# Attention row maxima transposed by VectorE, and fp32 products of 128 rows issued as four 32-column tiles

**Trace summary.** One profiled execution on the slowest core, in us unless ns is written; L12 is line 12 of the kernel. 1 busy time (PEld: TensorE's weight loads), 2 busy tenths in 40 slices (PEclk: granted clock), 3 DMA queues, 4 the chain that ended last, 5 costly groups with the idle time before them and its releaser, 6 DMA issues.

```text
span 245.8 us, 6577 instructions
## 1 busy us (share of the span) xinstructions
PE 235.0 (96%) x2436; PEld 151.4 (62%) x2436; DVE 209.6 (85%) x524; ACT 187.5 (76%) x407; POOL 78.8 (32%) x126
## 2 busy tenths in 40 slices
PE   7999999999999999999999999999999999999923
PEld 3686855666766455476766666576667666675512
DVE  3589999999999999999999999999998776853044
ACT  3483988858989868698884777987789978899810
POOL 7597747744390120127010012401004120242010
PEclk9999999999999999999999999999999999999985
DMA  6400000000000001000000000000000000000000
GB/s 167 132 1 3 4 4 3 3 0 5 0 7 1 0 3 43 3 0 4 4 0 23 25 3 0 4 4 0 25 1 3 5 0 25 0 3 5 21 0 21
DMA packets 5742, 3.42 MB, mean 14 GB/s; under 512 B 488, under 2 KB 5552, under 8 KB 5712
## 3 DMA queue, kind: packets, MB, share of 16 engines
q1 hardware_dynamic: 5136, 2.56, 3.6%
q10 hardware_dynamic: 576, 0.46, 0.6%
HBM read 1.84 MB, written 1.05 MB: 12 GB/s over the span
## 4 chain that ended last, share of the span: by engine, by line
PE 88%; DVE 8%; issue 1%; ACT 1%; POOLq 0%; POOL 0%; DVEq 0%
PE ctx_ps L1087 27%; PE ps L1063 19%; PE ps L1049 19%; DVE part_max L844 4%; PE ps L1107 3%; PE ps L1070 3%; PE ps L1147 3%; PE ps L1179 2%; PE ctx_ps L1095 2%; PE ps L1161 2%; PE ps L1168 2%; PE ps L1154 2%; PE ps L1174 2%; PE ps L1141 2%; DVE result L1004 1%
## 5 line engine op out<-in xcount | busy, mean ns | idle before, releaser
L844 DVE TENSOR_REDUCE part_max<-ps 128x1 f32<-128x512 f32 (+3 forms) x288 | 170.3, 652 | 7.1 <-PE ps L1063 5.3
L745 ACT ACTIVATE probs<-ps 128x512 f32<-128x512 f32 x208 | 103.9, 600 | 17.6 <-PE ps L1049 16.9
L1063 PE MATMUL ps<-k_stack,q_stack 48*128 48x512 f32 (+3 forms) x320 | 92.1, 411 | 0.0
L1049 PE MATMUL ps<-q_stack,k_stack 50*128 50x256 f32 (+3 forms) x512 | 90.2, 321 | 0.2 <-ACT probs L745 0.2
L1087 PE MATMUL ctx_ps<-probs,v_aug 128*32 128x256 f32 (+3 forms) x1024 | 73.8, 399 | 0.0
L1049 PEld LDWEIGHTS ps<-q_stack,k_stack 50*128 50x128 f32 x512 | 60.4, 185 | 16.8 <-DVE part_max L844 5.9
L1063 PEld LDWEIGHTS ps<-k_stack,q_stack 48*128 48x128 f32 x320 | 49.0, 185 | 24.6 <-DVE part_max L844 11.1
L715 POOL TENSOR_SCALAR_AFFINE_SELECT probs<-probs 128x512 f32<-128x512 f32 x32 | 20.3, 640 | 104.3 <-ACT probs L745 77.1
L742 ACT ACTIVATE probs<-ps 128x512 f32<-128x512 f32 (+3 forms) x96 | 41.6, 502 | 8.4 <-PE ps L1049 8.0
L1087 PEld LDWEIGHTS ctx_ps<-probs,v_aug 128*32 128x32 f32 x1024 | 25.6, 109 | 22.0 <-issue 5.0
L1070 PE MATMUL ps<-mask_half,ident_half 64*128 64x128 bf16 x256 | 29.2, 222 | 0.0
(11 more groups left out here) (94 smaller groups left out, 169.3 us busy)
## 6 DMA issues: line engine op xcount, KB each, us to landing
x_sb<-in_L_attn_hidden_states SPq DMA_DIRECT2D x3, 256.0 KB, 5.2
out_x<-result SPq DMA_DIRECT2D x2, 256.0 KB, 2.3
out_x<-result SPq DMA_DIRECT2D x4, 128.0 KB, 1.8
x_sb<-in_L_attn_hidden_states SPq DMA_DIRECT2D x2, 128.0 KB, 3.0
wmod<-in_L_wmod ACTq DMA_DIRECT2D x1, 256.0 KB, 5.3
q_stack<-max_row SPq DMA_DIRECT2D x16, 4.0 KB
wmod<-in_L_wmod ACTq DMA_DIRECT2D x1, 128.0 KB, 2.8
expert_w<-in_L_ffn_expert_W SPq DMA_DIRECT2D x1, 128.0 KB, 4.5
```

The source lines that it names most:

```text
L745: drained(act.activation(probs[:, :, prob_columns(b)].rearrange("p (n e) q -> p e n q", e=2)[:, e], bank.rearrange("p (n q) -> p n q", n=2 ...
L844: dve.tensor_reduce(part_max[:, n % 2, i, heads[0]:heads[-1] + 1:2, c], banks[:, 0, 0:len(heads) * width].rearrange("p (e k) -> p e k", k= ...
L1049: last = pe.matmul(out_at, k_stack[at:at + rows, p, j * P:(j + 1) * P], q_stack[at:at + rows, p, tile * P + q0:(tile + tiles) * P], start= ...
L1063: last = pe.matmul(banks[:, 0, m * width:(m + 1) * width], q_stack[at:at + ROWS, p, tile * P:(tile + 1) * P], k_stack[at:at + ROWS, p, c * ...
```

**Timings so far.**

| | us |
|---|---|
| median of three runs | 247.76 |
| range of the three | 246.36 to 247.97 |
| profiled execution | 247.55 |
| its span | 245.8 |
| TensorE busy (2436 instructions) | 235.0 (96%) |
| VectorE busy | 209.6 (85%) |
| ScalarE busy | 187.5 (76%) |
| GpSimd busy | 78.8 (32%) |

**Reference program.**

```python
h = _layernorm(x) * (1 + ca) + sa
q, k, v = (h @ Wq.T), (h @ Wk.T), (h @ Wv.T)          # each as 8 heads of 16
scores = einsum('bhqd,bhkd->bhqk', q, k) / 16 ** 0.5
probs = softmax(where(causal, scores, -inf))
x = x + ga * einsum('bhqk,bhkd->bhqd', probs, v)
h = _layernorm(x) * (1 + cb) + sb
p = softmax(h @ gate_W.T)                              # 8 gate values per token
tpi = (p > 0.3)                                        # used as an index: only experts 0 and 1 can count
cnt = sum(tpi[:, :, None] == arange(8), axis=1)
final = einsum('neh,ne->nh', einsum('nd,ehd->neh', h, expert_W), cnt * p)
x = x + gb * final @ out_W.T
```

**Modification.** Four things change at once.

- `max_t` moves. Instead of a transpose on TensorE, a PSUM bank and a copy on ScalarE, VectorE transposes the 128x32 tile of the pieces in 32x32 blocks, straight into `max_row`. Each of the four blocks of 32 tokens then holds its rows in its own 32 partitions, and SyncE moves them with four transfers of rows of 32 numbers. For that the four shift rows of a pair lie next to each other (rows 62 to 65), q_stack is laid out by token tile and pair, the three products of the second head of a pair move to the end of its half, and score products read 64 rows and not 50, maxima products of the second head 64 and not 48.
- The filling of `spread` takes 12 selects where it took 6, each of half the size.
- Projections, values, logits and expert products are issued as four products of 32 output rows each, like the probability products.
- The table `ORDER` is another one, and the planner's estimates are adjusted.

```diff
+SHIFT_ROW = TILE - SHIFT_ROWS
+SQUARE = 32
...
-ACT_STAGES = {"spread", "project_wide", "weights", "gated_weights", "expert_out", "norm_t", "values", "max_t", "scores", "norm2_t"}
+ACT_STAGES = {"spread", "project_wide", "weights", "gated_weights", "expert_out", "norm_t", "values", "scores", "norm2_t"}
 VEC_STAGES = {"modulation", "gates", "project", "maxima", "context_t", "logits", "ffn"}
 PAIR_STAGES = {"ffn"}
+COLUMN_STAGES = {"probs_v", "values", "project", "project_wide", "logits", "ffn"}
 
...
-    return "columns" if s[0] == "probs_v" else "full"
+    return "columns" if s[0] in COLUMN_STAGES else "full"
...
-        "max_t": (440, [("act", 480), ("sp", 1200)], ROWS_TO_SCORES),
+        "max_t": (0, [("vec", 130 / share), ("sp", 2400 / share)], ROWS_TO_SCORES),
...
-    "BTTTTTAAVVBAAVBMMBMBBMAMABTMAMMMMMMAXXAVMXMTMBTMMXVMAMBMMAMMBABMAMVSMSBMMMMXSAMMMSXSSASXMMSMMXASSTMM"
+    "TTTBTTAAMBBMMAVMAAABBMMBMMVAMMMVMAATXMTBXBMXMXMMVMMAMVBMMMAAMBAMMVSMSSMMXMTSMAMMXTSBSASMMMMXTSSAXPTS"
...
-        q_stack = sb("q_stack", [P, PAIRS, S], F32R)
+        q_stack = sb("q_stack", [P, 2, NT, PAIRS // 2, P], F32R)
...
-        max_piece = sb("max_piece", [P, 2, TG, 2, SHIFT_ROWS, HALF // 2], F32R)
-        max_row = sb("max_row", [SHIFT_ROWS * HALF, 2, GROUP], F32)
-
-        spread = sb("spread", [P, 2, 2, PAIRS, 2, TILE // HD, HD], F32R)
+        max_piece = sb("max_piece", [P, 2, SQUARE], F32R)
+        max_row = sb("max_row", [P, 2, SQUARE], F32)
+
...
+        def max_columns(n, tiles):
+
+            return max_piece[:, n % 2, 0:2 * SHIFT_ROWS * HALF // 2 * tiles].rearrange(
+                "p (e a i n) -> p e a i n", e=2, a=SHIFT_ROWS, n=HALF // 2)
...
-                    (tile, tiles), pair = BLOCKS[n // 2], pair_of(n, 0)[0]
-                    sp.wait_ge(act_drained, act_slot[step] + 1)
-                    for a in range(2):
-                        row = TILE * a + ROWS
-                        sp.dma_start(q_stack[row:row + SHIFT_ROWS, pair:pair + 2,
-                                             tile * P:(tile + tiles) * P].bitcast(F32),
-                                     max_row[HALF * a:HALF * (a + 1), n % 2, 0:tiles * P]).then_inc(max_in[n], 16)
+                    tile, tiles = BLOCKS[n // 2]
+                    sp.wait_ge(max_ready, n + 1)
+                    rows_in = q_stack[SHIFT_ROW:SHIFT_ROW + 2 * SHIFT_ROWS, n % 2, tile:tile + tiles].bitcast(F32)
+                    rows_in = rows_in.rearrange("a i n (b r) -> a (i n) b r", r=SQUARE)
+                    for b in range(P // SQUARE):
+                        sp.dma_start(rows_in[:, :, b, :],
+                                     max_row[SQUARE * b:SQUARE * b + 2 * SHIFT_ROWS * HALF // 2 * tiles, n % 2, :]
+                                     ).then_inc(max_in[n], 16)
...
-                            part = spread[:, qk, k, :, :, r, :].rearrange("p n e d -> p (n e) d")
-                            pool.affine_select(out=part, in_=part, compare_op=ALU.not_equal, fill=1.0, base=0,
-                                               pattern=[[-HD, NH], [-1, HD]],
-                                               channel_multiplier=1).then_inc(const_ready, 1)
+                            for e in range(2):
+                                part = spread[:, qk, k, :, r + (P // HD - NPR) * e, :]
+                                pool.affine_select(out=part, in_=part, compare_op=ALU.not_equal, fill=1.0,
+                                                   base=-HD * e, pattern=[[-2 * HD, PAIRS], [-1, HD]],
...
-                        drained(act.copy(q_stack[:, p, cols], bank[:, 0:width]))
+                        drained(act.copy(q_stack[:, p // 2, first:first + tiles, p % 2, :],
+                                         bank[:, 0:width].rearrange("p (t q) -> p t q", q=P)))
...
-                elif step[0] == "max_t":
-                    n = step[1]
-                    if n >= 2:
-                        act.wait_ge(max_in[n - 2], 16 * SHIFT_ROWS)
-                    tiles = BLOCKS[n // 2][1]
-                    drained(act.copy(max_row[:, n % 2, 0:tiles * P], bank[0:SHIFT_ROWS * HALF, 0:tiles * P]))
...
+                elif step[0] == "max_t":
+
+                    n = step[1]
+                    dve.wait_ge(vec_order, made[("max_sum", n)])
+                    if n >= 2:
+                        dve.wait_ge(max_in[n - 2], 16 * (P // SQUARE))
+                    dve.transpose(max_row[:, n % 2, :], max_piece[:, n % 2, :].bitcast(F32)).then_inc(max_ready, 1)
...
-                    rows = ROWS + SHIFT_ROWS
                     if j == tile and e == 0:
-                        pe.wait_ge(max_in[n], 16 * 2)
...
-                        last = pe.matmul(out_at, k_stack[at:at + rows, p, j * P:(j + 1) * P],
-                                         q_stack[at:at + rows, p, tile * P + q0:(tile + tiles) * P],
+                        last = pe.matmul(out_at, k_stack[at:at + TILE, p, j * P:(j + 1) * P],
+                                         q_stack[at:at + TILE, p // 2, tile + q0 // P:tile + tiles, p % 2, :],
...
+                        max_rows = TILE if at else ROWS
...
-                    last = pe.matmul(out_at, w_t[:, qk, :], h_t[:, columns(g)],
-                                     start=True, stop=True)
+                    for v in range(0, P, VW):
+                        last = pe.matmul(out_at[v:v + VW], w_t[:, qk, v:v + VW], h_t[:, columns(g)],
+                                         start=True, stop=True)
...
-                        last = pe.matmul(bank[:, t * D:(t + 1) * D], h_t[:, (first + t) * P:(first + t + 1) * P],
-                                         w_t[:, 2, :], start=True, stop=True)
-                elif step[0] == "max_t":
-
-                    n = step[1]
-                    pe.wait_ge(max_ready, n + 1)
-                    for i in range(BLOCKS[n // 2][1]):
-                        last = pe.transpose(bank[0:SHIFT_ROWS * HALF, i * P:(i + 1) * P],
-                                            max_piece[:, n % 2, i].rearrange("p e a n -> p (e a n)").bitcast(F32),
-                                            ident[:, :])
+                        for v in range(0, P, VW):
+                            at = (first + t) * P + v
+                            last = pe.matmul(bank[v:v + VW, t * D:(t + 1) * D], h_t[:, at:at + VW], w_t[:, 2, :],
...
-                        last = pe.matmul(banks[:, 0, t * NE:(t + 1) * NE], h2_t[:, t * P:(t + 1) * P], gate_w_t[:, :],
-                                         start=True, stop=True)
+                        for v in range(0, P, VW):
+                            last = pe.matmul(banks[v:v + VW, 0, t * NE:(t + 1) * NE],
+                                             h2_t[:, t * P + v:t * P + v + VW], gate_w_t[:, :],
+                                             start=True, stop=True)
...
-                        last = pe.matmul(banks[:, t // 2, (t % 2) * 2 * D:(t % 2 + 1) * 2 * D],
-                                         h2_t[:, t * P:(t + 1) * P], ffn_w[:, :, :].rearrange("p e d -> p (e d)"),
-                                         start=True, stop=True)
+                        for v in range(0, P, VW):
+                            last = pe.matmul(banks[v:v + VW, t // 2, (t % 2) * 2 * D:(t % 2 + 1) * 2 * D],
+                                             h2_t[:, t * P + v:t * P + v + VW],
+                                             ffn_w[:, :, :].rearrange("p e d -> p (e d)"), start=True, stop=True)
```

More of the change, by code:

```diff
@@ L238, in estimate @@
         if score_slots(n) == HALF:
-            return [(s[2] % 2, w / 2.4 + 32)], [("act", w * 0.833 + 51)] + mask, 175
-        return [(s[2], w / 2.4 + 20)] * 2, [("act", 2 * w * 0.833 + 51)] + mask, 175
+            return [(s[2] % 2, w / 2.4 + 32)], [("act", w * 0.833 + 62)] + mask, 175
+        return [(s[2], w / 2.4 + 20)] * 2, [("act", 2 * w * 0.833 + 62)] + mask, 175
     if kind == "maxima":
         w = maxima_width(s[1], s[2], s[4])
-        t = w / 2.4 + 18 + (165 if s[4] == key_chunks(s[1]) - 1 else 0)
+        t = w / 2.4 + 18 + (150 if s[4] == key_chunks(s[1]) - 1 else 0)
         return [(s[3][0] % 2, t * len(s[3]))], [("vec", len(s[3]) * w * 1.042 + 63)], 145
@@ L673, in _ @@
                 elif step[0] == "spread_zeros":
-                    pool.memset(spread[:, :, :, :, :, :, :].rearrange("p a k n e r d -> p (a k n e r d)").bitcast(F32),
+                    pool.memset(spread[:, :, :, :, :, :].rearrange("p a k n r d -> p (a k n r d)").bitcast(F32),
                                 0.0).then_inc(const_ready, 1)
@@ L749, in _ @@
                     _, g, p, qk = step
-                    cols, width = columns(g), GROUPS[g][1] * P
+                    (first, tiles), cols, width = GROUPS[g], columns(g), GROUPS[g][1] * P
                     if qk:
@@ L922, in _ @@
                     tiles = BLOCKS[n // 2][1]
-                    whole = neg_max[:, 0:tiles * HALF].rearrange("p (i n e) -> p i e n", n=2, e=2)
```

(5 more changed lines are left out.)

43 lines of the change are left out of this document (23 added, 20 removed).

**Outcome.** The edit saved 1.3% of the run time.

The changed kernel takes **243.89 us** (median of 4 runs, 243.19 to 244.38) beside 247.87 for the kernel before (4 runs, 246.36 to 249.17): ratio 0.9868, 95% interval 0.9826 to 0.9910. The forecast was 246.8 in a range of 242.0 to 251.0: faster, as forecast, but by 3 to 4 us where 0.8 was expected. The profiled execution takes 243.40 us, 241.6 of it span.

The account below looks back on a forecast made before the run. VectorE and TensorE were taken as both full, VectorE setting the pace until about 165 us, TensorE behind that. Terms 0.9 + 0.9 - 2.0 + 0.05 - 0.5 - 0.15 = -0.8 took 247.55 to 246.8 us, range 242.0 to 251.0.

Parts of the forecast that it names:

- later stretch and tail: Behind VectorE's full stretch: -2.0 us from score products ahead, transposes gone and fewer visits; logits in the serial tail -0.15.
- VectorE's transposes, +0.9: Twelve 128x32 transposes of the maxima on VectorE at 0.10 us, nine in the full stretch: +0.9 us (0 to 1.6).
- the transfers, covered: Four SyncE transfers per item for two, 2.4 us of issues for 1.2, taken as covered by the reductions in between.
- the third rival: Maxima arrive late at the score products after 3.2 to 4.4 us and stall TensorE: 252 us, chance 0.10.
- the visits: TensorE entering whole-array form costs 0.20 us, column form 0.14: 1.5 us saved in all, 0.6 in the later stretch.
- the half of it, +0.9: New order asks VectorE for three more reductions by pass 80, 1.8 us; half taken: +0.9 us (0 to 1.8).
- VectorE's idle 1.5 us in the full stretch can shrink: VectorE between 25 and 150 us: its idle time shrinks as TensorE is less full, -0.5 us (0 to -1.5).
- at the price of 128 columns: A token tile's logits or values as eight column-tile instructions cost 0.22 us, against 0.2 to 0.24: no gain.
- rival 1: TensorE is the bound all the way, so all its relief, 4.7 us, comes through: 242.9 us, chance 0.27.
- The start was forecast at +0.05: Twelve selects filling the spreading matrix end between 8.6 and 10.4 us, first spreading product at 10.06: +0.05 us (0 to 0.4).
- The second: Small values and logits instructions on TensorE are paced by issue, not columns, from about 0.046 us each: 250.9 us, chance 0.08.
- The fourth: Four column tiles sharing one moving operand don't run at once; projections, values, expert products take four times as long: over 260 us, chance 0.02.

Follow-up runs that it names:

- e5: Changed kernel with 24 maxima products of 512 columns issued three times each, between the 30th and 198th reduction: 247.76 us.
- e1: Changed kernel's code with the order table of the kernel before: 254.38 us, ratio 1.0301 to the kernel before.
- e12: Kernel before's table with maxima transposed by VectorE and placed by four transfers, products of the whole array as before: 255.53 us, ratio 1.0332.
- e3: Changed kernel with projections, values, logits and expert products of the whole array again: 246.91 us, ratio 1.0004 to the kernel before.
- e10: Changed kernel with projections, values and expert products of the whole array again, logits still in column tiles: 245.88 us, ratio 0.9944 to the kernel before.
- e9: Changed kernel with the logits alone of the whole array again: 244.41 us, ratio 0.9877 to the kernel before.
- e11: Kernel before, in its own table, with the column tiles alone, maxima still transposed by TensorE: 246.35 us, ratio 0.9978.
- e7: Changed kernel with 8 more VectorE reductions of 512 columns between the 30th and 170th reduction: 249.96 us, ratio 1.0110 to the kernel before.
- e4: Changed kernel with maxima transposed by TensorE again, copied by ScalarE and placed by two transfers, column tiles and new table kept: 258.86 us, ratio 1.0487.
- e2: Kernel before, code unchanged, with the changed kernel's order table: 265.94 us, ratio 1.0529, from three of its eight runs.
- e6: Changed kernel with 24 maxima products of 512 columns issued three times each, behind the 248th reduction: 249.60 us, ratio 1.0104 to the kernel before.

**Why the prediction was right and where it was wrong.**

**Right: where the engines are full.** VectorE is full up to about 165 us, TensorE behind that, and the tail is serial. The rest of the span was forecast at -2.15 (later stretch and tail) and came to -1.9 by the cut at the 225th reduction; in the tail, from the last probability product to the end, 0.4 went (13.0 to 12.6), the upper bound of that term. What the forecast drew from it for the stretch, that a saving on TensorE there counts only as far as VectorE has less to do, is refuted by e5.

**Right: VectorE's transposes, +0.9.** Eight lie ahead of the 225th reduction and take VectorE 0.98 us from their start to the next instruction's, 0.12 each, where they last 0.20; seven of them, 0.85, lie in the stretch. The Trainium skill, page "VectorE: DVE Perf Modes", section "The DRAIN you can't avoid", says that the next operation doesn't start until the pipe is empty, and adds that one that isn't held starts earlier; the prediction gave the first half alone, for the upper end of its term. The trace agrees with the second.

**Right: the transfers, covered.** No score product waits for the rows. The path has the length that the third rival gave it (0.20, three issues of 0.63, 1.7 from the fourth issue to the landing: 3.8 us, inside its 3.2 to 4.4, whose upper end counts the fourth issue twice). In e1 and e12, where the order doesn't cover it, the kernel is 7 to 8 us slower, more than the 5 that the rival had; the fall of the clock, which the rival didn't have, is a part of it.

**Right in number: the visits.** 0.20 for the whole array and 0.14 for the column form, counted in the order, gave 2.65, 2.2 and 0.75 more for e3, e10 and e9; 3.1, 2.5 and 1.1 were measured. Only e10 bears on visits alone: e9's number is luck, and e3 holds the logits too. For e11 the count, made after the run, gives +0.1, and -0.1 was measured.

**Not borne out, and not settled: "The table doesn't move the maxima later; at pass 80 it asks VectorE for three more" and the half of it, +0.9.** Cut at the 225th reduction, where both orders stand at about pass 64, the order cost VectorE nothing: up to there it has done 155 other instructions where it had done 146, and eight of the nine more are the transposes. But from the 225th to the 257th (about pass 85) after takes 1.1 us longer than before, with VectorE idle for 1.7 us where it was for 0.8. So the half was a guess on a point that the traces leave open: 0 or about 1, by where the stretch is taken to end.

**Wrong: "VectorE's idle 1.5 us in the full stretch can shrink", -0.5, and what it implied, that the rest of TensorE's relief "waits for a free bank".** I took a third of the idle time at a guess. It shrank by 1.4 (1.89 to 0.52 between the 17th and the 225th reduction), and the 208 reductions themselves, counted from one start to the next without the idle gaps, took 0.7 less (119.8 to 119.1 us); that fewer of them start late without a gap showing is the likely reason, not a shown one. So -2.1 for -0.5: a busy share of 98.6% hid how often TensorE was late. The relief there, counted from start to start, was 4.0 us (2.4 for the transposes of the maxima, 1.5 for the logits, 0.6 for the other column tiles, less 0.5 on other transposes); 2.1 came through on VectorE, and the other 1.9 are close to the 1.6 that e5 leaves unseen. They and the 1.1 us that VectorE has more to do stand in TensorE's row products, which take 3.1 us longer there (79.6 for 76.5).

**Wrong: the logits in column tiles "at the price of 128 columns".** They have 8 columns, and a tile costs 0.09, not 0.22. Three us of TensorE follow from it, twice the 1.5 that all the visits were to give; 1.1 of the three are seen (e9).

With these terms: +0.85 (transposes) + 0.25 (the other instructions, one more of them in the stretch) - 1.4 (idle) - 0.7 (reductions) gives -1.0 for the stretch, and -1.9 for the rest: -2.9, for 3.1 between the levels. So the time fell into the range of 242.0 to 251.0 because rival 1 had widened it; the forecast's own sum was short by 2.3 us, by the idle term above all.

The start was forecast at +0.05, on the first spreading product's time of 10.06 us. In after it waits for the twelve selects, which take 2.66 us where six took 1.80:

```profile
6.84 2.66 POOL L702 TENSOR_SCALAR_AFFINE_SELECT spread<-spread 128x64 fp32r<-128x64 f32 x12
8.76 0.85 DVE L911 TENSOR_TENSOR piece<-ps,piece 128x256 fp32r<-128x256 f32 x2 [1.24 <-PE ps L1159]
9.57 0.99 PEld L1118 LDWEIGHTS ps<-piece,spread 64*128 64x128 f32 x10 [0.79 <-DVE piece L911]
```

The first piece is there at 9.18, the selects end at 9.50 and the load follows at 9.57; in all seven traces with the early rise of the pace it stands 0.06 to 0.07 us behind the selects (the row above names the piece; in e1, e3, e9 and e12 the product's wait there is put down to the selects, L702). That is some 0.3 us at this place, inside the term's 0 to 0.4. Whether any of it reaches the time isn't shown, since no trace has the six selects with the early rise.

**The rivals.** The first came nearer than the forecast (242.9 us, 4.7 of relief, where 243.9 and 3.1 were measured) by a mechanism that holds by half: TensorE's time counts in the stretch too (e5), but VectorE's counts there as well (e7), so not all of the relief could come through. The second is refuted: 32 logits instructions are out in 0.37 us, 0.012 each, where it needed 0.046. The Trainium skill's 62 ns of sequencer time for a matmul with hardware decode off (page "TensorE: Matmul & The Clock Gate", section "Wait — 56ns, not 53.3ns?") doesn't bound these. The third is real in another order (e12), absent in this one. The fourth is refuted by the projections, 0.99 for 1.06.

What stays open: what the 32 transposes on TensorE cost by themselves in the new order, since there (e4) the waits for the pieces outweigh them; and how the gain divides between the order and the code, since either alone (e1, e2) brings new waits.

**What to carry to other kernels.**

Where two engines are over 98% busy in the same stretch, as here, a load on either can count for most of its size or more (4.35 of 6.0 and 5.6 of 4.8 us), and a relief of one came through here as far as the other had idle time and late starts to give up: add a known load to each in turn before calling one the bound, and measure the load where it stands alone. A written order and the code under it are one thing: a stage that changes engine has to be moved to where its new queue can afford the wait. Where an array form is entered and left often, count the visits in the order; that gave e10 to within 0.3 us. And look at the granted clock of every stretch before putting a longer time down to waits alone.

**What the runs showed of the hardware that was not expected.**

**TensorE's pace at the start has two levels.** The first projections in before and in after, both behind the same eight products of zeros (timeline: start, length, what):

```profile
1.24 3.59 PE L1095 MATMUL ctx_ps<-zeros 128*128 128x512 bf16 x8 [1.24 <-DVE zeros L834]
...
7.80 2.05 PE L1147 MATMUL ps<-h_t,w_t 128*128 128x256 f32 x4
```

```profile
1.24 3.52 PE L1106 MATMUL ctx_ps<-zeros 128*128 128x512 bf16 x8 [1.24 <-DVE zeros L839]
...
7.58 1.07 PE L1159 MATMUL ps<-h_t,w_t 128*32 128x256 f32 x16 [0.32 <-ACT h_t L780]
```

Before's four instructions of 256 columns start 0.43 us apart from the second on, after's sixteen, four abreast, 0.22: the lower and the upper of the two levels, 1.2 and 2.4 GHz. The granted clock (the first number behind the engines) reads 1.00 for both:

```profile
7.80:9.60 1.80, 1.80 (x5) 1.38 (x5) 0.08 (x1) 0.37 (x1) 1.62 (x5) 1.00 0.53 159
```

```profile
7.60:8.60 1.00, 1.00 (x17) 0.47 (x17) 0.00 (x0) 0.33 (x1) 1.00 (x6) 1.00 0.83 232
```

That 1.00 is no reading: the trace's record of the granted clock begins at 9.7 us in before and at 4.6 us in after, and a stretch ahead of it counts as full. In all fourteen traces the record begins either at 4.6 to 5.9 us, with the 17th reduction at 23.8 to 24.4, or at 9.5 to 10.6, with the 17th at 24.9 to 26.0. In after the pace is the upper one from the first transposes at 4.9 us, in before only from 9.6. It isn't the code: e6, which is after's code up to 178 us, has the lower level there, and its 17th reduction starts at 25.2 us for 23.8. The test kernels with ten runs or more show both levels (e11: six of 246.25 to 246.35 and four of 247.09 to 247.6).

**Small matmuls in column tiles.** Ahead of the tail, sixteen instructions of 32 rows and 8 columns take 0.11 to 0.14 us from the first start to the last, under 0.01 each, in four tiles; of the whole array, four take 0.33 to 0.36.
